# Attention scores from 32-row tiles with zero products between them, causal maxima masked on VectorE, ScalarE tables loaded by hand

## The chip, the cores and the metric

The kernel runs on the 8 cores of one Trainium2 chip; each core computes one sequence of the batch and none waits for another. The metric is the device time of the slowest core in microseconds, as the median of several executions. Cores 0 to 3 are one die, cores 4 to 7 the other. Granted clock means the share of its full speed that TensorE was granted: its two levels are 2.4 GHz (1.0) and 1.2 GHz (0.5), and a mean lies between them.

## What is computed

Four layers, each an attention followed by a feed-forward or expert block, with a layer norm after each of the eight. Each core holds 512 positions of 128 channels. Layers 0, 1 and 3 have 16 heads of 8 channels and share the function that the change rewrites:

```python
# layer 0: rotary positions on half of each head, no mask
scores = jnp.einsum('bhqd,bhkd->bhqk', q, k) / jnp.sqrt(jnp.float32(DH))
attn = jax.nn.softmax(scores, axis=-1)
ctx = jnp.einsum('bhqk,bhkd->bhqd', attn, v)
# layer 1: causal, a bias linear in the distance, a temperature
att = jnp.einsum('bqhd,bkhd->bhqk', q, k) * scale
att = att / temperature
bias = jnp.where(causal[None, :, :], slopes[:, None, None] * rel[None, :, :], -jnp.inf)
w = jax.nn.softmax(att + bias[None, :, :, :], axis=-1)
# layer 3: rotary positions, causal
att = jnp.einsum('bhqd,bhkd->bhqk', q, k) * scale
att = jax.nn.softmax(jnp.where(causal[None, None], att, -jnp.inf), axis=-1)
```

## The kernel before

The program is eight stages in a row, called here by layer: attention L0, experts L0, attention L1, feed-forward L1, attention L2, experts L2, attention L3, experts L3. `attention_phase` is called for L0 (`a0`), L1 (`a1`) and L3 (`a3`). Each engine has a block written out by hand, and semaphores order the engines.

A head takes 32 rows: q and k are stored transposed with four heads below each other on the 128 partitions (a group; `NG` = 4 groups), in 32-row quadrants `R * j`. The 8 channels of a head stand there as a high part, a low part and a copy, so that one pass keeps fp32 accuracy. A pair is two heads of a group.

Each score matrix is computed twice. The first product (**M**, `max_fill`) has queries as the stationary operand, 128 queries by up to 512 keys in a bank; VectorE (DVE) reduces it to row maxima, which are written into a spare column of `q_cat`; four transposes and a copy on ScalarE (ACT) turn that into `q_shiftT`. The second product (**S**, `exp_fill`) has keys stationary and gives scores minus the maximum, transposed; ACT takes the exponential into a ring of `RING` buffers, and in the causal layers GpSimd (POOL) clears what is above the diagonal. The value product (**V chunk**, `times_v`, line 336) adds probabilities times values for the four heads of a group as four column tiles of 128 rows by 32 columns, `tile_position=(0, R * j)`.

Before the change a score product reads all 128 rows. To pick one head out, the keys stand in `k_maskT`, four copies per group in which the rows of the other heads are zero. For group 0 ACT and DVE make them by a multiplication with `head_mask`; for groups 1 to 3 POOL clears three buffers at the start of the phase (line 482) and SyncE (SP) copies the 32-row pieces by 12 DMAs (line 227), after which the same queue issues the loads of the next stage's weights.

The order on TensorE (PE) is a loop over slots. Slot s holds M number s, at four places a group's transposes or a pair's shift transposes, S number s - `LAG`, and a V chunk where `pv_at` says so. `a0` has 8 fills per pair, 64 in all, `LAG` 12; `a1` and `a3` have 6 per pair, 48 in all, `LAG` 10, and a fill may hold both heads of a pair. In the causal layers each M is followed by a bf16 product with `mask_qk` that adds the mask (line 302). M and S fills rotate through three banks each.

`keep_clock_up` (line 70) issues products of zeros, 512 columns each, where PE would wait. ACT's function tables are loaded by 12 automatic instructions, each ahead of the first use of another function.

## Time and profile before

| | us |
|---|---|
| median of 3 runs | 530.23 (526.73 to 530.55) |
| the profiled execution, its own time | 530.08 |
| its span (first to last instruction, slowest core, 7) | 528.4 |
| spans of the eight cores | 522.7 to 528.4 |
| die 0 / die 1, median of the cores' spans | 523.5 / 527.1 |
| mean granted clock of the cores | 0.900 to 0.914 |
| busy in the span: PE / DVE / ACT / POOL | 459.8 / 316.1 / 276.1 / 183.8 |

The span is 1.7 us less than the execution's own time; what lies around it is not an instruction of an engine. PE is busy for 87% of the span. Busy time of a matmul in the profile is modelled and runs beyond its streaming time, so two neighbouring records overlap; what a product costs PE is read from one start to the next. By stage: to 27.5 us the start of attention L0, to 93.7 its slots, to 104.0 its end; to 187.0 experts L0; to 200.6 the start of attention L1, to 255.3 its slots, to 265.0 its end; to 310.0 feed-forward L1; to 331.0 attention L2; to 365.0 experts L2; to 375.5 the start of attention L3, to 437.2 its slots, to 448.0 its end; then experts L3.

### The profile page before, as it was taken

How to read it: one execution, taken by the hardware profiler on the slowest of the kernel's cores; microseconds unless marked ns; L12 is line 12 of the kernel's file. 1: busy time of each engine (PE TensorE's matmuls, PEld its weight loads, DVE VectorE, ACT ScalarE, POOL GpSimd, SP SyncE). 2: the span in 40 equal slices, each digit the busy share in tenths (PEclk: the TensorE clock that was granted, in tenths of full speed). 3: DMA queues.
4: the chain of work that ended last, by engine and by line, in shares of the span. 5: the costliest groups of instructions: out<-in, count | busy, mean ns of one | idle time of the engine just before them, and what ended most of it. 6: DMA issues, size and time to landing. Idle time of an engine off the chain costs nothing. (4 is left out here: it accounts for less than half of the span.)

```text
span 528.4 us, 8756 instructions; the slowest of 8 cores (522.7 to 528.4 us)
## 1 busy us (share of the span) xinstructions
PE 459.8 (87%) x2284; PEld 290.3 (55%) x2284; DVE 316.1 (60%) x633; ACT 276.1 (52%) x508; POOL 183.8 (35%) x214
## 2 busy tenths in 40 slices
PE   5779999798999779998878989888799998789993
PEld 2555444364677547655457645554676554556662
DVE  4677773367999656664352145663665513696985
ACT  1167767276875227656276212651475551955761
POOL 6240000047798242023233010444422230253660
PEclk9789999977999988999999998788788888869997
DMA  3016900000000001700000020000055000000000
GB/s 90 0 44 188 306 33 0 1 1 2 1 1 0 2 0 44 232 6 1 1 2 1 1 76 0 1 1 0 11 180 191 1 2 1 1 0 2 0 2 20
DMA packets 7847, 19.10 MB, mean 36 GB/s; under 512 B 2516, under 2 KB 5088, under 8 KB 7160
## 3 DMA queue, kind: packets, MB, share of 16 engines
q1 hardware_dynamic: 7364, 17.82, 11.1%
q10 hardware_dynamic: 436, 0.73, 0.6%
q8 instruction: 21, 0.34, 0.3%
q14 instruction: 26, 0.21, 0.1%
HBM read 15.92 MB, written 0.26 MB: 31 GB/s over the span
## 5 line engine op out<-in xcount | busy, mean ns | idle before, releaser
L612 DVE TENSOR_REDUCE a_maxima<-a_banks 128x1 f32<-128x512 f32 (+1 forms) x160 | 96.9, 634 | 48.9 <-PE a_banks L302 33.9
L468 ACT ACTIVATE a_probs<-a_banks 128x512 f32<-128x512 f32 (+2 forms) x160 | 82.4, 569 | 39.4 <-PE a_banks L278 36.4
L278 PE MATMUL a_banks<-a_k_maskT,a_qT 128*128 128x512 f32 (+1 forms) x192 | 73.5, 413 | 3.0 <-DVE a_maxima L612 1.8
L278 PE MATMUL a_banks<-a_q_shiftT,a_k_maskT 128*128 128x512 f32 (+1 forms) x192 | 68.1, 398 | 3.0 <-ACT a_q_shiftT L462 2.4
L278 PEld LDWEIGHTS a_banks<-a_k_maskT,a_qT 128*128 128x128 f32 x192 | 39.3, 207 | 30.5 <-issue 29.3
L514 POOL TENSOR_SCALAR_AFFINE_SELECT a_probs<-a_probs 128x128 f32<-128x128 f32 (+1 forms) x84 | 27.4, 330 | 77.6 <-ACT a_probs L468 76.4
L1530 POOL TENSOR_TENSOR m_hid_lo<-m_gelu,m_hid_hi 128x512 fp32r<-128x512 f32 x23 | 32.7, 1438 | 37.2 <-DVE m_hid_hi L1582 21.9
L336 PE MATMUL a_banks<-a_probs,v_heads 128*32 128x512 f32 (+3 forms) x384 | 41.0, 518 | 1.0 <-POOL a_probs L514 1.0
L278 PEld LDWEIGHTS a_banks<-a_q_shiftT,a_k_maskT 128*128 128x128 f32 x192 | 36.2, 203 | 8.6 <-issue 7.1
L1007 POOL TENSOR_TENSOR m_up<-m_gate,m_up 128x512 f32<-128x512 f32 x21 | 29.8, 1425 | 7.4 <-ACT m_gate L988 7.4
L302 PE MATMUL a_banks<-mask_qk_sb,ident_b_sb 128*128 128x128 bf16 x128 | 30.4, 242 | 0.0
L1503 ACT ACTIVATE m_gelu<-m_hid_bank,m_b_sb 128x512 f32<-128x512 f32 x32 | 21.7, 684 | 14.1 <-PE m_hid_bank L700 10.4
L999 POOL TENSOR_TENSOR m_w_lo<-weights,m_w_hi 128x384 fp32r<-128x384 f32 x20 | 25.1, 1264 | 11.4 <-ACT m_w_hi L939 6.6
L517 POOL TENSOR_TENSOR a_rstd<-a_var_eps,neg_half 128x4 f32<-128x4 f32 x3 | 3.1, 1023 | 74.4 <-DVE a_var_eps L63 74.4
L698 PE MATMUL m_out_bank<-m_hid_hi,m_w_hi 128*128 128x512 f32 x51 | 22.2, 435 | 7.4 <-POOL m_hid_lo L1530 3.3
L73 PE MATMUL a_banks<-zeros 128*128 128x512 bf16 x100 | 27.3, 409 | 0.3 <-PEq L2065 0.3
L241 PE MATMUL a_banks<-ident_sb,q_cat 128*128 128x128 f32 x144 | 24.4, 297 | 3.1 <-DVE a_qk_tmp L602 3.1
L1040 DVE TENSOR_TENSOR m_hid_lo<-m_up,m_hid_hi 128x512 fp32r<-128x512 f32 x22 | 24.2, 1108 | 0.9 <-ACT m_hid_hi L962 0.9
L962 ACT ACTIVATE m_hid_hi<-m_up 128x512 fp32r<-128x512 f32 x22 | 13.9, 631 | 15.0 <-PE m_out_bank L700 12.4
L241 PEld LDWEIGHTS a_banks<-ident_sb,q_cat 128*128 128x128 f32 x144 | 18.0, 152 | 5.5 <-issue 5.1
L462 ACT ACTIVATE a_q_shiftT<-a_banks 128x512 fp32r<-128x512 f32 x24 | 14.4, 602 | 12.5 <-PE a_banks L241 12.1
L699 PE MATMUL m_out_bank<-m_hid_lo,m_w_hi 128*128 128x512 f32 x51 | 20.9, 409 | 0.0
(366 smaller groups left out, 1000.1 us busy)
## 6 DMA issues: line engine op xcount, KB each, us to landing
weights<-in_m_w SPq DMA_DIRECT2D x1, 4224.0 KB, 16.5
...
```

What stands on the lines that cost most here:

```text
L73: nc.tensor.matmul(bank, const["zeros"][:, 0:P], const["zeros"][:, :], start=True, stop=True)
L241: m = nc.tensor.transpose(by_tile(bank)[:, t, :], tiles[t], ident[:, :])
L278: return nc.tensor.matmul(out, lhs, rhs, start=True, stop=not mask_follows)
L302: m = nc.tensor.matmul(bank[:, at + t * P:at + k_len[t]], ident_b[:, :], mask_qk[:, :], start=False, stop=True)
L336: m = nc.tensor.matmul(banks[R * j:R * j + R, ACC, S - lens[kt]:S], v_heads[:, kt, g * HG + j, :], probs[:, n % RING, i * lens[kt]:(i + 1) ...
L468: nc.scalar.activation(probs[:, n % RING, 0:len(some) * lens[kt]], banks[:, st_bank[n], 0:len(some) * lens[kt]], ACT.Exp, scale=exp_scale) ...
L514: nc.gpsimd.affine_select(first, first, pattern=[[0, len(some)], [1, P]], compare_op=ALU.is_ge, fill=0.0, base=0, channel_multiplier=-1).t ...
L612: V.tensor_reduce(maxima[pair % 2][:, t, first:first + len(some)], banks[:, S1[n % 3], 0:len(some) * k_len[t]].rearrange("p (j k) -> p j k ...
L999: nc.gpsimd.tensor_tensor(w_parts[1][:, k % WRING, :], raw[:, k, :], w_parts[0][:, k % WRING, :], ALU.subtract).then_inc(w_lo_pool, 1)
L1007: nc.gpsimd.tensor_tensor(up[k % RING][:, :], gate[k % RING][:, :], up[k % RING][:, :], ALU.mult).then_inc(gated_done, 1)
L1040: V.tensor_tensor(hid[k % HRING][1][:, :], up[k % RING][:, :], hid[k % HRING][0][:, :], ALU.subtract).then_inc(hid_lo, 1)
L1530: nc.gpsimd.tensor_tensor(lo[:, :], gelu[i][:, :], hi[:, :], ALU.subtract).then_inc(lo_by_pool, 1)
```

## The change

- The masked keys go. Scores are products of 32 rows (`tile_position=(R * j, 0)`) straight from `kT` and `qT`. With `k_maskT` go POOL's clearing, the 12 DMAs, the multiplications by `head_mask`, that input and a third set of transposes for group 0; DVE copies the first keys, ACT the first queries at once.
- A fill holds one head. In the causal layers a head has three fills: keys 512; 384 and 128; 256 (M), and the like for S. The number of fills stays.
- Every slot begins with a product of zeros, 128 by 128 rows and columns by 256 columns in bf16; in the first `LAG` slots, where there is no S, it is two of 384.
- The causal mask of M is added on DVE, ahead of the row maxima. The mask products on S in the first pairs of L1 stay on PE.
- V chunks: in L0 still 16, at least four slots apart; in the causal layers three per group. `RING` is 20.
- SP issues the later loads at once at the start of the phase.
- Tables: nine `preload_act_table` at chosen places instead of the 12 automatic ones. At the start of the program there are 7 zero products instead of 13.

The diff, cut to its core (in the elided parts: semaphores, the same preload line at the other stages, names):

```diff
-        lens = [S - P * kt if causal else S for kt in range(NT)]
-        k_len = [P * (t + 1) if causal else S for t in range(NT)]
-
-
-
-        def fills_of(pair):
-            a, b = (HG // 2 * (pair % 2) + i for i in range(2))
+
+
+
+        def max_blocks():
             if not causal:
-                return [(t, (j,)) for j in (a, b) for t in range(NT)], [(kt, (j,)) for kt in range(NT) for j in (a, b)]
-            return ([(3, (a,)), (2, (a,)), (3, (b,)), (2, (b,)), (1, (a, b)), (0, (a, b))],
-                    [(0, (a,)), (0, (b,)), (1, (a,)), (1, (b,)), (2, (a, b)), (3, (a, b))])
+                return [[(t, 0, S)] for t in range(NT)]
+            return [[(3, 0, S)], [(2, 0, 3 * P), (0, 3 * P, P)], [(1, 0, 2 * P)]]
+
+        def exp_blocks():
+            if not causal:
+                return [[(kt, 0, 0)] for kt in range(NT)]
+            return [[(0, 0, 0)], [(1, 0, P), (3, 3 * P, 3 * P)], [(2, 0, 2 * P)]]
 
         PAIRS = 2 * NG
-        MAX, EXP = ([(pair, *fill) for pair in range(PAIRS) for fill in fills_of(pair)[i]] for i in range(2))
+        EXP_BLOCKS = exp_blocks()
+        CHUNKS = len(EXP_BLOCKS)
+        MAX = [(pair, j, blocks) for pair in range(PAIRS) for j in range(2) for blocks in max_blocks()]
+        EXP = [(pair, j, c) for pair in range(PAIRS) for c in range(CHUNKS) for j in range(2)]
+        MAX, EXP = ([(pair, 2 * (pair % 2) + j, what) for pair, j, what in fills] for fills in (MAX, EXP))
         NF = len(MAX)
...
-        TRANSPOSE_AT = (4, 7, 9) if not causal else (4, 6, 7)
+        TRANSPOSE_AT = (7, 9, 10) if not causal else (6, 7, 9)
+
+        IDLE_ALONE, IDLE_BOTH, IDLE_TAIL = (384, 384), (256,), (256,)
...
-        kT = [sb(f"kT{g}", [P, S], F32R) for g in range(1, NG)]
-        k_maskT = [sb(f"k_maskT{g}", [P, HG, S], F32R) for g in range(NG)]
+        kT = [sb(f"kT{g}", [P, S], F32R) for g in range(NG)]
...
-        RING = 16
+        RING = 20
...
-        pv_at = {(g, kt): last_exp(g, kt) + (6 if last_exp(g, kt) + 3 >= TAIL else 4 if causal else 3)
-                 for g in range(NG) for kt in range(NT)}
-        out_at = [pv_at[g, NT - 1] + 1 for g in range(NG)]
+
+        pv_at = {}
+        for g in range(NG):
+            for c in range(CHUNKS):
+                there = exp_of(g, c, HG - 1)
+                pv_at[g, c] = there + (6 if there + 3 >= TAIL else 4 if causal else 3)
+                if c and g < NG - 1:
+                    pv_at[g, c] = max(pv_at[g, c], pv_at[g, c - 1] + 4)
+        out_at = [pv_at[g, CHUNKS - 1] + 1 for g in range(NG)]
         back_at = [out_at[g] + (4 if out_at[g] + 4 < TAIL else 7) for g in range(NG)]
...
-            sp.wait_ge(rows_cleared, 1)
-            for g in range(1, NG):
-                sp.wait_ge(kT_ready, g)
-                for j in range(HG):
-                    rows = slice(R * j, R * (j + 1))
-                    sp.dma_start(k_maskT[g][rows, j, :].bitcast(FP32), kT[g - 1][rows, :].bitcast(FP32)).then_inc(rows_copied[g - 1], 16)
...
-                if g == 0:
-                    transposes(K_COPY_BANK, stacked(k_cat, g), k_copy_psum)
...
-            def scores(out, j, keys_first, g, q_src, q_at, k_at, mask_follows):
-
-                k, q = k_maskT[g][:, j, k_at], q_src[:, q_at]
-                lhs, rhs = (k, q) if keys_first else (q, k)
-                return nc.tensor.matmul(out, lhs, rhs, start=True, stop=not mask_follows)
+
+            def rows_of(j):
+                return slice(R * j, R * (j + 1))
+
+            def idle(bank, cols):
+
+                if cols:
+                    nc.tensor.matmul(bank[:, 0:cols], const["zeros"][:, 0:P], const["zeros"][:, 0:cols], start=True,
+                                     stop=True)
 
...
-                pair, t, some = MAX[n]
+                pair, j, blocks = MAX[n]
                 g = pair // 2
                 if n % (2 * NU) == 0:
                     pe.wait_ge(qT_ready, g + 1)
-                    if g:
-                        pe.wait_ge(rows_copied[g - 1], 16 * HG)
-                    else:
-                        pe.wait_ge(projection_read, 1)
-                        pe.wait_ge(masked_by_act, 1)
-                if g == 0 and 1 in some:
-                    pe.wait_ge(masked_by_dve, 1)
-                if n == NU:
-                    pe.wait_ge(masked_by_act, 3)
+                    pe.wait_ge(*((kT_ready, g) if g else (first_kT_ready, 1)))
+                if n == 0:
+                    pe.wait_ge(projection_read, 1)
                 if n >= len(S1):
                     pe.wait_ge(max_done, n - len(S1) + 1)
                 bank = banks[:, S1[n % 3], :]
-                for i, j in enumerate(some):
-                    at = i * k_len[t]
-                    m = scores(bank[:, at:at + k_len[t]], j, False, g, qT[g], slice(t * P, (t + 1) * P),
-                               slice(0, k_len[t]), mask_follows=causal)
-                    if causal:
-                        m = nc.tensor.matmul(bank[:, at + t * P:at + k_len[t]], ident_b[:, :], mask_qk[:, :],
-                                             start=False, stop=True)
+                for cols in IDLE_ALONE if n < LAG else IDLE_BOTH:
+                    idle(bank, cols)
+                for t, at, keys in blocks:
+                    m = nc.tensor.matmul(bank[:, at:at + keys], qT[g][rows_of(j), t * P:(t + 1) * P],
+                                         kT[g][rows_of(j), 0:keys], start=True, stop=True, tile_position=(R * j, 0))
                 m.then_inc(s1_psum, 1)
 
             def exp_fill(n):
-                pair, kt, some = EXP[n]
+                pair, j, c = EXP[n]
...
-                for i, j in enumerate(some):
-                    at = i * lens[kt]
-                    bank = banks[:, st_bank[n], at:at + lens[kt]]
-                    m = scores(bank, j, True, g, q_shiftT[pair % 2], slice(S - lens[kt], S), slice(kt * P, (kt + 1) * P),
-                               mask_follows=masked_on_pe(n))
+                    pe.wait_ge(kT_ready, NG - 1)
+                bank = banks[:, st_bank[n], :]
+                if n + LAG >= NF:
+                    for cols in IDLE_TAIL:
+                        idle(bank, cols)
+                for kt, at, col in EXP_BLOCKS[c]:
+                    m = nc.tensor.matmul(bank[:, at:at + S - col], kT[g][rows_of(j), kt * P:(kt + 1) * P],
+                                         q_shiftT[pair % 2][rows_of(j), col:S], start=True, stop=not masked_on_pe(n),
+                                         tile_position=(R * j, 0))
                     if masked_on_pe(n):
-                        m = nc.tensor.matmul(bank[:, 0:P], mask_qk[:, :], ident_b[:, :], start=False, stop=True)
+                        m = nc.tensor.matmul(bank[:, at:at + P], mask_qk[:, :], ident_b[:, :], start=False, stop=True)
                 m.then_inc(st_psum, 1)
...
-            def mask_keys(j):
-                return nc.scalar.activation(k_maskT[0][:, j, :], banks[:, K_BANK[0], :], ACT.Copy,
-                                            scale=head_mask[:, j:j + 1])
...
-            for j in (2, 3):
-                mask_keys(j).then_inc(masked_by_act, 1)
...
-            for g in range(1, NG):
-                m = nc.gpsimd.memset(k_maskT[g][:, :, :].bitcast(FP32), 0.0)
-            m.then_inc(rows_cleared, 1)
...
-            dve.wait_ge(*const["head_mask_loaded"])
-            dve.wait_ge(k_copy_psum, 1)
-            V.tensor_scalar(k_maskT[0][:, 1, :], banks[:, K_COPY_BANK, :], head_mask[:, 1:2], None,
-                            ALU.mult).then_inc(masked_by_dve, 1)
+            dve.wait_ge(kT_psum, 1)
+            V.tensor_copy(kT[0][:, :], banks[:, K_BANK[0], :]).then_inc(first_kT_ready, 1)
...
+            def mask_diagonal(n):
+                for t, at, keys in MAX[n][2]:
+                    last = at + keys
+                    if t == 2:
+
+                        blocks = banks[:, S1[n % 3], last - P:last + P].rearrange("p (b k) -> p b k", b=2)
+                        m = V.tensor_tensor(blocks, blocks, mask_qk[:, :].unsqueeze(1).to_broadcast([P, 2, P]), ALU.add)
+                    elif t:
+                        m = V.tensor_tensor(banks[:, S1[n % 3], last - P:last], banks[:, S1[n % 3], last - P:last],
+                                            mask_qk[:, :], ALU.add)
+                m.then_inc(masked, 1)
+
+            if causal:
+                dve.wait_ge(s1_psum, 1)
+                mask_diagonal(0)
             for n in range(NF):
-                pair, t, some = MAX[n]
-                first = some[0] % 2
-                dve.wait_ge(s1_psum, n + 1)
-                V.tensor_reduce(maxima[pair % 2][:, t, first:first + len(some)],
-                                banks[:, S1[n % 3], 0:len(some) * k_len[t]].rearrange("p (j k) -> p j k", j=len(some)),
-                                AX.X, ALU.max).then_inc(max_done, 1)
+                pair, j, blocks = MAX[n]
+                if causal and n + 1 < NF:
+
+                    dve.wait_ge(s1_psum, n + 2)
+                    mask_diagonal(n + 1)
+                dve.wait_ge(masked if causal else s1_psum, n + 1)
+                for t, at, keys in blocks:
+                    m = V.tensor_reduce(maxima[pair % 2][:, t, j % 2:j % 2 + 1], banks[:, S1[n % 3], at:at + keys], AX.X,
+                                        ALU.max)
+                m.then_inc(max_done, 1)
                 if n % NU == NU - 1:
                     heads_here = slice(2 * pair, 2 * pair + 2)
                     dve.drain()
@@ -979,6 +982,7 @@
             convert_picks(1)
             for k in range(EARLY + 4, WRING):
                 split_hi(k)
+            nc.scalar.preload_act_table(ACT.Silu)
...
                 split_hi(k)
+            nc.scalar.preload_act_table(ACT.Silu)
             ahead = 0
...
-                keep_clock_up(nc, idle_bank[:, :], const, 13)
+                keep_clock_up(nc, idle_bank[:, :], const, 7)
```

How PE's order moves in the slots of attention L0, second pair. `k_maskT1` and `kT1` are the keys of group 1, `q_shiftT1` the queries of the pair with their maxima in. Before:

```order
L278 MATMUL a0_banks<-a0_k_maskT1,a0_qT1 128x512
L278 MATMUL a0_banks<-a0_q_shiftT1,a0_k_maskT0 128x512
L278 MATMUL a0_banks<-a0_k_maskT1,a0_qT1 128x512
L241 MATMUL a0_banks<-ident_sb,q_cat 128x128 x4
L278 MATMUL a0_banks<-a0_q_shiftT1,a0_k_maskT0 128x512
```

And now:

```order
L277 MATMUL a0_banks<-zeros 128x256
L294 MATMUL a0_banks<-a0_kT1,a0_qT1 128x512
L316 MATMUL a0_banks<-a0_q_shiftT1,a0_kT0 128x512
L277 MATMUL a0_banks<-zeros 128x256
L294 MATMUL a0_banks<-a0_kT1,a0_qT1 128x512
L243 MATMUL a0_banks<-ident_sb,q_cat 128x128 x4
L316 MATMUL a0_banks<-a0_q_shiftT1,a0_kT0 128x512
```

Each slot has gained a product of zeros on the whole array (L277, L243 and V chunks use 128 rows, L294 and L316 32). Counted over each stage from its first score product to its last V chunk, places where two neighbours differ in the shape of their tile were 25 in each of the three stages and are 178 in L0, 148 in L1 and 139 in L3.

PE in attention L1, where M has blocks of the causal shape. Before:

```order
L278 MATMUL a1_banks<-a1_k_maskT2,a1_qT2 128x512
L302 MATMUL a1_banks<-mask_qk_sb,ident_b_sb 128x128
L241 MATMUL a1_banks<-ident_sb,q_cat 128x128 x4
L278 MATMUL a1_banks<-a1_q_shiftT1,a1_k_maskT1 128x256 x2
L278 MATMUL a1_banks<-a1_k_maskT2,a1_qT2 128x384
L302 MATMUL a1_banks<-mask_qk_sb,ident_b_sb 128x128
L278 MATMUL a1_banks<-a1_q_shiftT1,a1_k_maskT1 128x128 x2
```

And now:

```order
L277 MATMUL a1_banks<-zeros 128x256
L294 MATMUL a1_banks<-a1_kT2,a1_qT2 128x512
L316 MATMUL a1_banks<-a1_q_shiftT1,a1_kT1 128x256
L333 MATMUL a1_banks<-a1_probs,v_heads 32x512 x4
L277 MATMUL a1_banks<-zeros 128x256
L294 MATMUL a1_banks<-a1_kT2,a1_qT2 128x384
L294 MATMUL a1_banks<-a1_kT2,a1_qT2 128x128
```

The mask products are gone, the zero products have come.

DVE at the start of the slots of attention L1. Before:

```order
L593 TENSOR_SCALAR a1_k_maskT0<-a1_banks,head_mask_sb 128x512
L612 TENSOR_REDUCE a1_maxima0<-a1_banks 128x1 x4
L612 TENSOR_REDUCE a1_maxima0<-a1_banks 128x2 x2
L620 COPY q_cat<-a1_maxima0 128x4x2
L612 TENSOR_REDUCE a1_maxima1<-a1_banks 128x1 x4
```

And now:

```order
L578 CAST a1_kT0<-a1_banks 128x512
L600 TENSOR_TENSOR a1_banks<-a1_banks,mask_qk_sb 128x128
L598 TENSOR_TENSOR a1_banks<-a1_banks,mask_qk_sb 128x256
L615 TENSOR_REDUCE a1_maxima0<-a1_banks 128x1
L600 TENSOR_TENSOR a1_banks<-a1_banks,mask_qk_sb 128x128
L615 TENSOR_REDUCE a1_maxima0<-a1_banks 128x1 x2
```

The mask of the next fill is added ahead of the maxima of this one, so DVE waits for M number n + 1 before it reduces number n.

## Rows read from the trace of the kernel before

**Rows 1.** Busy time by stretch (start:end, us, PE, PEld, DVE, ACT, POOL, PEclk, DMA), core 7

```profile
27.50:93.70 66.20, 60.66 (x324) 33.11 (x324) 43.10 (x79) 45.57 (x87) 5.70 (x7) 0.97 0.39 114
...
200.60:255.30 54.70, 51.39 (x405) 33.82 (x404) 31.04 (x63) 34.71 (x72) 15.02 (x39) 0.99 0.24 69
...
375.50:437.20 61.70, 57.59 (x388) 37.84 (x388) 31.03 (x63) 35.73 (x72) 19.06 (x52) 0.80 0.25 82
```

**Rows 2.** Timeline of PE: an 8-row product between 128-row ones (start, us)

```profile
134.93 0.39 PE L699 MATMUL m_out_bank<-m_hid_lo,m_w_hi 128*128 128x512 f32 x1
135.16 0.40 PE L700 MATMUL m_out_bank<-m_hid_hi,m_w_lo 128*128 128x512 f32 x1
135.48 0.50 PE L887 MATMUL m_c_bank<-m_coefT_hi,m_pick 8*128 8x512 f32 x1
135.83 0.38 PE L887 MATMUL m_c_bank<-m_coefT_lo,m_pick 8*128 8x512 f32 x1
136.14 0.50 PE L698 MATMUL m_g_bank<-m_xT_hi,m_w_hi 128*128 128x512 f32 x1
136.48 0.39 PE L699 MATMUL m_g_bank<-m_xT_lo,m_w_hi 128*128 128x512 f32 x1
```

**Rows 3.** Timeline of PE: zero products

```profile
117.71 1.46 PE L73 MATMUL m_out_bank<-zeros 128*128 128x512 bf16 x6
119.11 0.48 PE L887 MATMUL m_c_bank<-m_coefT_hi,m_pick 8*128 8x512 f32 x1
```

**Rows 4.** Timeline of PE: attention L0, around a value chunk

```profile
50.28 0.40 PE L278 MATMUL a_banks<-a_q_shiftT,a_k_maskT 128*128 128x512 f32 x1
50.60 1.07 PE L336 MATMUL a_banks<-a_probs,v_heads 128*32 128x512 f32 x8
51.60 0.50 PE L278 MATMUL a_banks<-a_k_maskT,a_qT 128*128 128x512 f32 x1
51.94 0.40 PE L278 MATMUL a_banks<-a_q_shiftT,a_k_maskT 128*128 128x512 f32 x1
```

**Rows 5.** Groups of PEld: line op out<-in xcount | busy us, mean ns

```profile
L278 PEld LDWEIGHTS a_banks<-a_k_maskT,a_qT 128*128 128x128 f32 x192 | 39.3, 207 | 30.5 <-issue 29.3
...
L73 PEld LDWEIGHTS a_banks<-zeros 128*128 128x128 bf16 x100 | 10.3, 103 | 10.4 <-issue 4.4
```

**Rows 6.** Timeline of PE: attention L1, around a causal mask

```profile
226.79 0.40 PE L278 MATMUL a_banks<-a_k_maskT,a_qT 128*128 128x512 f32 x1
...
227.07 0.42 PE L278 MATMUL a_banks<-a_q_shiftT,a_k_maskT 128*128 128x384 f32 x1
227.33 0.60 PE L241 MATMUL a_banks<-ident_sb,a_outT 128*128 128x128 f32 x4
```

**Rows 7.** Groups of DVE by form, 200 to 252 us (attention L1)

```profile
L612 DVE TENSOR_REDUCE a_maxima<-a_banks 128x1 f32<-128x512 f32 x16 | 11.0, 690 | 3.9 <-PE a_banks L302 3.6
L612 DVE TENSOR_REDUCE a_maxima<-a_banks 128x1 f32<-128x384 f32 x16 | 8.9, 555 | 4.5 <-PE a_banks L302 4.5
...
L612 DVE TENSOR_REDUCE a_maxima<-a_banks 128x2 f32<-128x256 f32 x8 | 3.4, 424 | 1.4 <-PE a_banks L302 1.1 <-issue 0.3
...
L602 DVE TENSOR_TENSOR a_qk_tmp<-a_banks,a_r_sum 128x128 f32<-128x128 f32 x2 | 0.6, 292 | 0.1
```

**Rows 8.** Timeline of POOL and DVE, 9.1 to 18.2 us

```profile
10.47 5.29 POOL L482 MEMSET a_k_maskT<- 128x2048 f32 x3
...
10.63 5.78 DVE L532 TENSOR_SCALAR a_x_in<-x_sb,a_norm,a_rstd 128x128 f32<-128x128 f32 x4 [1.27 <-POOL a_rstd L480]
```

**Rows 9.** Timeline of DVE, 97 to 127 us

```profile
102.29 1.12 DVE L636 TENSOR_SCALAR x_sb<-a_qk_rot,a_mean_var,a_rstd 128x128 f32<-128x128 f32 x4 [1.29 <-POOL a_rstd L517]
```

**Rows 10.** Timeline of DVE and PE, 188 to 195 us

```profile
189.32 2.90 DVE L540 TENSOR_SCALAR a_b_part<-a_b_part,ident_sb 2x384 f32<-2x384 f32 x1
...
193.06 0.71 PE L354 MATMUL a_banks<-a_b_parts,ones_row 2*128 2x256 f32 x4 [1.87 <-DVE a_b_parts L542]
```

**Rows 11.** Chain that ended last (start, us, engine, line)

```profile
454.18 1.28 ACT L1503
```

89 lines of the change are left out of this document (42 added, 47 removed).

## The prediction

> **What bounds the kernel now.** I read the busy time by stretch first. In the slots of the three changed stages PE is busy for 60.66 of 66.20 us (L0), 51.39 of 54.70 (L1) and 57.59 of 61.70 (L3), DVE for 43, 31 and 31, ACT for 46, 35 and 36 [rows 1]. So PE sets the pace there, with gaps of 5.5, 3.3 and 4.1 us in all. The granted clock is 0.97 and 0.99 in L0 and L1 (nearly always the 2.4 GHz level) and 0.80 in L3, where part of the time is spent at 1.2 GHz. What the change gives PE to do or takes from it therefore goes nearly one to one into the time, as long as no other engine comes up to PE's length. Outside these stages the change touches only the table loads.
>
> PE's records overlap, so I price by the step from one start to the next. Between equals a product of 512 columns takes 0.23, as from 134.93 to 135.16 [rows 2].
>
> **Part by part.**
>
> *Changes of tile shape.* The one mixed stretch of this trace that looks like the new slots is a 128-row product, two of 8 rows (a 32-row tile), and 128 rows again: from 135.16 to 136.48 is 1.32 us for four steps that are 0.92 between equals [rows 2]. Two changes cost 0.40, 0.20 each. Column tiles are a second witness: from 50.28 to 51.94 is 1.66 us for an S, a V chunk and an M [rows 4]. The eight records of the chunk come in two sets of four that run side by side, and each set streams its 512 columns twice: by a step of 0.215 the chunk is 0.86. Less that and two steps of 0.23, 0.34 is left for two changes, 0.17 each. I take 0.20, which is the like case, with 0.17 as the lower row. In the order such changes go from 25 to 178 in the slots of L0 (+153), to 148 in L1 (+123) and to 139 in L3 (+114): +390. That is 153 x 0.20 = 30.6 us, 123 x 0.20 = 24.6 us, and in L3 at its lower mean clock (a factor of 1.15, since part of the cost is a wait that need not follow the clock; 1/0.80 = 1.25 would be its most) 114 x 0.20 x 1.15 = 26.2 us. This is the largest term, and the whole forecast rests on it.
>
> *Products of zeros.* Six of 512 columns start at 117.71 and the next product at 119.11: with 0.1 of that for the change of shape, 0.217 each [rows 3]; I use 0.215. L0 has 25,600 columns of them in its slots, which is 50 x 0.215 = 10.8 us; L1 and L3 have 19,968 columns, 39 x 0.215 = 8.4 us, in L3 at 0.80 of the clock 10.5. A change into a product of zeros must load weights too, and these load in 103 ns, those of a score in 207 [rows 5]. Where the load isn't hidden this gives back 0.09 at each of the 76, 58 and 54 changes into zeros: -6.8, -5.2, and -5.9 in L3. That is an assumption about what the 0.20 is made of: its bounds are 0 and these figures.
>
> *M and S side by side.* M and S are now often in different row quadrants: 40 pairs of neighbours in L0, 20 in each causal stage. No row of the trace has two row tiles in flight. Its column tiles do run side by side, four within one step [rows 4]. Between no overlap (0) and full overlap (0.22) I take half: -0.11 x 40 = -4.4, -2.2, and -2.7 in L3. The Trainium skill, "TensorE: Matmul & The Clock Gate", Part 3 on packing small matmuls, says that products in distinct row groups run at the same time, with 3.07 times the speed for four of 32 rows. By that rule this term would be double, and the sum some 9 us lower; no run here has shown it yet.
>
> *Causal masks leave PE.* From 226.79 to 227.33 is 0.54 us for an M of 512, its mask and an S of 384 [rows 6]; 512 and 384 columns at 0.23 for 512 are 0.40, so the mask costs at most 0.14, at least the 0.055 of its 128 columns. I take 0.11: 64 masks of M in each causal stage, -7.0 in L1, -8.7 at L3's clock. The third set of four transposes at each start goes too, -0.6 once in each (L0's I count; the others lie beside waits).
>
> *The masks on DVE.* The maxima of a head take 690, 555, about 290 (128 columns, as in L602) and 424 ns; the masks add one of 256 columns, about 424, and two of 128, 292 each [rows 7]: 2.97 us a head, 47.5 for 16, with copies and outputs 51 us. PE has then 70 to 78 us to do in these stages, which covers it. If the cover were gone (below), DVE would set the pace.
>
> *Gaps.* PE waits less when its own line is longer. Of the gaps of 5.5, 3.3 and 4.1 us two thirds go: -3.7, -2.2, -2.7. The rest are the waits at a stage's first maxima and in its tail.
>
> Sums: L0 30.6 + 10.8 - 6.8 - 4.4 - 0.6 - 3.7 = +25.9. L1 24.6 + 8.4 - 5.2 - 7.0 - 2.2 - 2.2 = +16.4. L3 26.2 + 10.5 - 5.9 - 8.7 - 2.7 - 2.7 = +16.7. Together +59. The first slots of L0 follow a start with 6 fewer products of zeros, and I add 3 us for slots at the lower clock (0 to 6; no row has it). Slots: **+62**.
>
> *What the starts give back.* In L0 POOL clears three buffers from 10.47 to 15.76, and the four DVE subtractions beside it take 5.78 us [rows 8]; four of the same form without POOL take 1.12 [rows 9]. PE waits for them, so -4.4 of the 4.66. In L1 an operation of 2 partitions by 384 takes 2.90 us beside the same clearing, and PE waits 1.87 for what follows [rows 10]: -2.2 with what else is freed there. L3 has no such bias step: 0. DVE's copy of the first keys and ACT's earlier copy of the queries cut the chain of masked copies by one to two ACT operations: -0.5 a stage, -1.5 in all.
>
> *Table loads.* One is 1.28 us, here on the chain that ended last [rows 11]. Of the 12, ten stand at the head of work that PE waits for; by hand they come while ACT waits. Bounds: half of them already hidden, -5; all ten, -12.8. I take -10, since nearly each is followed by an operation that PE needs. Starts and tables: **-18**.
>
> *Costed at nothing.* The 12 row DMAs go, and with them the waits behind which SP issued the next stage's weight loads; these arrive sooner, which nobody needs. They may collide with the first parameter loads: 0 to +5. V chunks later by a slot or more: the ring of 20 covers it. Six exponentials of a pair instead of wider ones: the number of fills is the same, so ACT stays at 46 and 36 us.
>
> Against the profiled execution: 530.1 + 62 - 18 = **574 us**. The median of the runs is 530.2, so nothing has to be carried over.
>
> **The rivals.**
>
> *A: the shapes change for nearly nothing (faster).* If the array need not be emptied between 32-row products and zeros, or if the neighbours overlap so far that it is hidden, the 81.4 us of changes fall away. L0's slots are then 66.2 + 25.9 - 30.6 = 61.5. In L1 and L3 PE would need 46.5 and 52, and DVE becomes the bound with its 51 us plus its waits for M number n + 1, some 55 in each stage. Together 171 against 182.6, so 530 - 11 - 18 + 3 = **505 us**. For it: neighbours of the same tile shape are free, the products of 8 rows behind each other too. Against it: both kinds of change in the trace, rows 2 and 4, cost 0.17 to 0.20, and I found none that is cheaper. It decides from a change that costs under 0.10: there the result is 574 - 41 = 533, no difference.
>
> *B: half of the changes is hidden.* A change may cost 0.10 to 0.15 where a product of zeros, with its short load of weights, is on one side, as nearly all the new ones have. Beyond the 0.09 that I have taken off, that gives **533 to 553 us**.
>
> *C: the clock falls.* The 32-row products fill a quarter of the array, and L3 has already a granted clock of 0.80 with full products [rows 1]. If 49 of the 245 us that the slots then take were granted 1.2 GHz, they take twice as long: **623 us**. For it: L3. Against it: the zeros in each slot, and L0 and L1 at 0.97 and 0.99 today.
>
> *D: the change doesn't do what it says.* Without the emptied array the zeros are mere work; that case is within A and B.
>
> **How the numbers follow.** The forecast (a change costs 0.17 to 0.20, clock as now) gets 0.64, with its own range from 553 to 600; B 0.12; A 0.11, since rows speak against it but they are few and none has the new form; C 0.13. The predicted time is the forecast's, 574. The range leaves out A and the lower end of B, and the end of C: 535 to 623. A measurement of this kernel can tell about 1% from no change. Faster by over 1%: A and a sliver of B, 0.12. Within 1%: 525 to 535, 0.05. Slower: 0.83.
>
> **What the changed profile would show.** (1) Slots of L0 about 92 us long, of L1 71, of L3 78, with PE busy throughout; (2) a step of 0.3 us or more at each change between L277 and L294 or L316, where it is now 0.23 between scores; if steps there are as short as the columns alone, A holds. (3) M and S starting within some ns of each other where their quadrants differ, if the overlap is full. (4) DVE idle for over 20 us in the slots of L1; if its idle time is near nothing, it has become the bound. (5) The first product of scores in L0 5 us sooner, L532 near 1.1 us. (6) A granted clock as before; 0.7 or less in the slots is rival C. (7) No table load in front of an operation that PE waits for. The forecast is wrong above all if the price of a change, read off two places, isn't the price of the new form.

## The result, and the profile after

The changed kernel takes 661.88 us (median of 4 runs, 658.81 to 665.11) against 530.07; the ratio is 1.250 with an interval from 1.242 to 1.259. I had forecast 574 with a range up to 623: the sign is right, the size is not. (The chip has a slower state, in which the cores of a die show a lower granted clock and take some per cent longer; it widens some ranges below, and the ratios leave such executions out.) The profiled execution has spans of 651.3 to 657.2 us, and a mean granted clock of 0.756 to 0.765 on every core, where before it was 0.900 to 0.914.

The same view as [rows 1], of the changed kernel on its slowest core, 2. The first line is the first 17 us of the slots of L0, the second the rest of them, then the slots of L1 and of L3. The columns are span of the stretch, busy time of PE, PEld, DVE, ACT and POOL, granted clock, share of the DMA engines and GB/s.

```profile
19.20:36.30 17.10, 17.10 (x79) 8.36 (x78) 11.17 (x19) 8.04 (x16) 5.46 (x7) 0.99 0.66 225
36.30:144.60 108.30, 105.24 (x333) 36.09 (x332) 35.66 (x61) 41.23 (x70) 0.00 (x0) 0.51 0.00 1
251.80:354.20 102.40, 100.11 (x408) 48.55 (x406) 43.81 (x126) 35.41 (x68) 15.12 (x39) 0.57 0.02 6
467.00:565.60 98.60, 96.34 (x391) 47.22 (x390) 43.70 (x126) 35.83 (x69) 19.04 (x51) 0.57 0.06 25
```

The slots of L0 take 125.4 us (66.2 before), those of L1 102.4 (54.7) and of L3 98.6 (61.7): 326 against 183 us, 144 more. All the loss is there; the remaining stages have become 15 us shorter. PE is busy nearly throughout, as forecast, but at a granted clock of 0.99 for 17 us only and at 0.51 from 36.3 us on: TensorE works at 1.2 GHz. In L1 and L3 it is 0.57. DVE is busy for 36 of 108 us.

PE's timeline in L0 while the clock was still 2.4 GHz (start in us, modelled duration):

```profile
33.40 0.49 PE L294 MATMUL a_banks<-a_kT,a_qT 32*128 32x512 f32 x1
33.40 0.49 PE L316 MATMUL a_banks<-a_q_shiftT,a_kT 32*128 32x512 f32 x1
33.83 0.28 PE L277 MATMUL a_banks<-zeros 128*128 128x256 bf16 x1
34.04 0.49 PE L294 MATMUL a_banks<-a_kT,a_qT 32*128 32x512 f32 x1
34.04 0.50 PE L316 MATMUL a_banks<-a_q_shiftT,a_kT 32*128 32x512 f32 x1
34.48 0.28 PE L277 MATMUL a_banks<-zeros 128*128 128x256 bf16 x1
```

And after it had fallen:

```profile
42.98 0.39 PE L277 MATMUL a_banks<-zeros 128*128 128x256 bf16 x1
43.31 0.79 PE L294 MATMUL a_banks<-a_kT,a_qT 32*128 32x512 f32 x1
43.31 0.79 PE L316 MATMUL a_banks<-a_q_shiftT,a_kT 32*128 32x512 f32 x1
44.03 0.39 PE L277 MATMUL a_banks<-zeros 128*128 128x256 bf16 x1
```

At full clock a slot takes 33.40 to 34.04, 0.64 us, at half clock 42.98 to 44.03, 1.05 us. Before, M and S took 0.46 together. M and S begin in the same instant: these products in different row quadrants overlap fully.

### The profile page after: what moved, and what is told of

The parts are those of the page before. It is cut to its first block and busy times, and to the rows that moved or that the text cites. A ratio compares the mean times of both kernels' runs of the same rounds, so it can differ in the third digit from the quotient of the medians.

```text
span 657.2 us, 9000 instructions; the slowest of 8 cores (651.3 to 657.2 us)
## 1 busy us (share of the span) xinstructions
PE 595.0 (91%) x2362; PEld 316.5 (48%) x2362; DVE 338.8 (52%) x761; ACT 276.5 (42%) x496; POOL 167.1 (25%) x205
## 5 line engine op out<-in xcount | busy, mean ns | idle before, releaser
L456 ACT ACTIVATE a_probs<-a_banks 128x512 f32<-128x512 f32 (+1 forms) x160 | 88.6, 555 | 115.8 <-PE a_banks L316 104.8
L615 DVE TENSOR_REDUCE a_maxima<-a_banks 128x1 f32<-128x512 f32 x192 | 102.8, 551 | 57.3 <-PE a_banks L294 56.7
L316 PE MATMUL a_banks<-a_q_shiftT,a_kT 32*128 32x512 f32 (+1 forms) x192 | 109.5, 598 | 2.1 <-ACT a_q_shiftT L450 2.1
L294 PE MATMUL a_banks<-a_kT,a_qT 32*128 32x512 f32 x192 | 109.6, 602 | 0.0
L277 PE MATMUL a_banks<-zeros 128*128 128x256 bf16 (+1 forms) x224 | 80.7, 386 | 4.5 <-ACT a_qT L419 2.2
L294 PEld LDWEIGHTS a_banks<-a_kT,a_qT 32*128 32x128 f32 x192 | 47.8, 267 | 42.7 <-issue 40.6
L333 PE MATMUL a_banks<-a_probs,v_heads 128*32 128x512 f32 (+3 forms) x384 | 65.1, 796 | 0.0
L277 PEld LDWEIGHTS a_banks<-zeros 128*128 128x128 bf16 x224 | 21.9, 106 | 82.5 <-issue 81.3
L316 PEld LDWEIGHTS a_banks<-a_q_shiftT,a_kT 32*128 32x128 f32 x192 | 51.6, 279 | 17.1 <-issue 15.2
L600 DVE TENSOR_TENSOR a_banks<-a_banks,mask_qk_sb 128x128 f32<-128x128 f32 x64 | 19.0, 297 | 48.4 <-PE a_banks L294 48.4
L243 PE MATMUL a_banks<-ident_sb,q_cat 128*128 128x128 f32 x144 | 34.5, 387 | 2.9 <-DVE a_qk_tmp L586 2.9
L243 PEld LDWEIGHTS a_banks<-ident_sb,q_cat 128*128 128x128 f32 x144 | 24.0, 198 | 9.9 <-issue 9.8
```

The source lines that it names most:

```text
L243: m = nc.tensor.transpose(by_tile(bank)[:, t, :], tiles[t], ident[:, :])
L277: nc.tensor.matmul(bank[:, 0:cols], const["zeros"][:, 0:P], const["zeros"][:, 0:cols], start=True, stop=True)
L294: m = nc.tensor.matmul(bank[:, at:at + keys], qT[g][rows_of(j), t * P:(t + 1) * P], kT[g][rows_of(j), 0:keys], start=True, stop=True, tile ...
L316: m = nc.tensor.matmul(bank[:, at:at + S - col], kT[g][rows_of(j), kt * P:(kt + 1) * P], q_shiftT[pair % 2][rows_of(j), col:S], start=True ...
L333: m = nc.tensor.matmul(banks[R * j:R * j + R, ACC, col:S], v_heads[:, kt, g * HG + j, :], probs[:, exp_of(g, c, j) % RING, at:at + S - col ...
L456: nc.scalar.activation(probs[:, n % RING, 0:width], banks[:, st_bank[n], 0:width], ACT.Exp, scale=exp_scale).then_inc(exp_done, 1)
```

## The experiments

Slots and clocks by run, as the median of the eight cores of the profiled execution (slots in us, granted clock behind):

| run | slots L0 | slots L1 | slots L3 | time, us |
|---|---|---|---|---|
| before | 66.2, 0.97 | 54.4, 1.00 | 60.0, 0.81 | 530 |
| changed | 125.2, 0.58 | 102.2, 0.57 | 98.7, 0.57 | 662 |
| e1, no zeros | 97.0, 0.54 | 85.9, 0.53 | 79.2, 0.53 | 600 |
| e6, 512 columns of zeros | 114.2, 0.75 | 96.5, 0.68 | 86.0, 0.76 | 642 |
| e3, 1024 columns | 105.1, 0.99 | 97.0, 0.81 | 92.6, 0.83 | 643 |
| e2, 128 rows, 256 columns | 71.2, 1.00 | 62.4, 0.91 | 62.9, 0.89 | 541 |
| e5, 128 rows, no zeros | 66.6, 1.00 | 60.0, 0.93 | 59.7, 0.94 | 523 |
| e4, zeros in free quadrants | 90.1, 0.85 | 116.3, 0.55 | 111.4, 0.59 | 671 |
| e7, these twice | 99.5, 0.84 | 120.7, 0.59 | 123.4, 0.54 | 701 |

Runs e1 to e4, e6 and e7 are one execution each, so a few us of their times mean nothing; the others are medians. 

**e1: no zeros.**

```diff
-        IDLE_ALONE, IDLE_BOTH, IDLE_TAIL = (384, 384), (256,), (256,)
+        IDLE_ALONE, IDLE_BOTH, IDLE_TAIL = (), (), ()
```

> The changed kernel without its products of zeros in the slots (all three lists empty); everything else as in it, the 32-row tiles too. Theory 1: the clock falls because products of 32 rows leave most of the array still; without the whole-array zeros the granted clock in the slots stays at 0.5 or comes closer to it (0.50 to 0.55), while the shape changes go, so a slot is some 0.7 us instead of 1.05; slots of L0 about 80 us, L1 and L3 about 75 each; total 560 us. Theory 2: the clock falls because PE stands still at the many changes of shape; with these gone it is granted 0.95 or more, DVE paces the slots, L0 58, L1 and L3 56 each, total 503 us.

599.8 us, longer than either theory had it. The slots of L0, L1 and L3 on core 0, columns as above:

```profile
19.90:117.00 97.10, 91.74 (x324) 37.75 (x324) 43.40 (x78) 45.92 (x85) 5.16 (x6) 0.56 0.12 39
218.50:304.10 85.60, 77.92 (x340) 43.07 (x340) 43.44 (x126) 34.68 (x69) 15.04 (x39) 0.54 0.01 2
416.20:495.80 79.60, 72.01 (x324) 41.70 (x324) 43.22 (x126) 34.92 (x69) 19.68 (x52) 0.53 0.07 26
```

With most changes of shape gone (PE's timeline has 51, 77 and 46 left of 178, 148 and 139) the clock is lower still, 0.53 to 0.56. Theory 2, that the standing still at shape changes lowers it, falls. The zeros and their changes cost 64 us in all at the low clock: they do not pay for themselves.

The run also shows that the fall needs no M and S side by side. On core 2 PE runs only M's and transposes of the array's full size up to the first S at 32.90 us, and the clock is already 0.50 from 22 to 24 us:

```profile
22.00:24.00 2.00, 2.00 (x6) 1.15 (x6) 2.00 (x4) 0.00 (x0) 2.00 (x2) 0.50 0.94 304
```

```profile
20.94 2.55 PE L294 MATMUL a_banks<-a_kT,a_qT 32*128 32x512 f32 x4 [0.18 <-DVE a_maxima L615]
...
32.90 0.46 PE L316 MATMUL a_banks<-a_q_shiftT,a_kT 32*128 32x512 f32 x1 [0.62 <-ACT a_q_shiftT L450]
```

**e2: scores over 128 rows.**

```diff
-                    m = nc.tensor.matmul(bank[:, at:at + keys], qT[g][rows_of(j), t * P:(t + 1) * P],
-                                         kT[g][rows_of(j), 0:keys], start=True, stop=True, tile_position=(R * j, 0))
+                    m = nc.tensor.matmul(bank[:, at:at + keys], qT[g][:, t * P:(t + 1) * P],
+                                         kT[g][:, 0:keys], start=True, stop=True)
```

and the like for S. The factor in the exponential becomes 1e-3.

> The changed kernel with its score products over all 128 rows (the sum over the four heads of a group in place of one head's scores, and a smaller factor in the exponential, so the output is not the reference's); the number and columns of products, the zeros, the masks on DVE stay. No change of shape but at the V chunks. Both theories: granted clock 0.95 or more in the slots of L0 and L1, slots of L0 73 us (66.2 of before + 10.8 of zeros - gaps), L1 54 and L3 60; total 520 to 530 us. If it stays near 0.5 here too, the zeros or the masks on DVE are to blame and both theories fall.

541.5 us. The three stages on core 2, a core whose clock did not fall in L1:

```profile
19.50:90.70 71.20, 67.44 (x412) 34.02 (x410) 43.85 (x78) 45.61 (x85) 5.57 (x7) 1.00 0.17 55
192.50:252.20 59.70, 52.12 (x408) 34.46 (x406) 42.08 (x126) 33.37 (x68) 14.94 (x39) 1.00 0.01 2
363.20:424.20 61.00, 52.45 (x392) 34.05 (x390) 42.20 (x126) 33.90 (x69) 19.16 (x52) 0.98 0.08 31
```

Apart from the factor in the exponential only the row count of the score products differs from the changed kernel, and with it what follows from it: no changes of shape at the zeros, and no M beside an S. The clock is back at 0.98 to 1.00; L0's slots are 71.2 us, forecast 73. So the form of the scores is the cause, not zeros, masks, ring or tables. The other values aren't it either: the kernel before computes the right ones with 128-row products at 0.97 [rows 1]. And e1 speaks against the changes of shape and against M beside S. L1 takes 59.7, not 54, which e5 explains. On four cores the clock fell to 0.81 in experts L0 and in L1, and these made the 541.

**e3 and e6: more columns of zeros.**

```diff
+        IDLE_ALONE, IDLE_BOTH, IDLE_TAIL = (512, 512), (512, 512), (512, 512)    # e3
+        IDLE_ALONE, IDLE_BOTH, IDLE_TAIL = (384, 384), (512,), (512,)            # e6
```

> The changed kernel with two zero products of 512 columns in each slot instead of one of 256. Theory 1 in the form that the share of whole-array work counts: two thirds of the slot's columns now use the whole array, the clock recovers to 0.9 or more, a slot is 0.43 (zeros) + 0.43 + the changes' rest = 0.98 us where it was 1.05: slots of L0 115 us, L1 95, L3 95; total 645 us, no slower than the changed kernel although it does more. If the 32-row products alone decide, however much stands between them, the clock stays at 0.5, a slot is 1.75 us and the total 770 us. Theory 2 (time lost at changes): the number of changes is the same but the slot longer; clock in between.

> The changed kernel with 512 columns of zeros in a slot instead of 256: the dose between the changed kernel (granted clock 0.58 in L0, 0.56 in L1) and the run with 1024 (0.97 and 0.85). If the share of the array at work decides gradually, the clock is 0.65 to 0.85 in L0 and the total between 640 and 665 us, no clear loss against 662 although 39 + 50 + 39 products' worth of columns are added. If it is a matter of shape alone: 0.55 and some 725 us.

642.95 and 642.41 us. L0, L1 and L3 of e3 on core 2, then L0 and L1 of e6 on core 0:

```profile
20.50:124.80 104.30, 100.18 (x467) 34.34 (x474) 46.85 (x78) 47.61 (x84) 5.16 (x6) 1.00 0.11 38
229.20:311.70 82.50, 79.23 (x448) 35.00 (x454) 43.71 (x126) 34.47 (x67) 15.14 (x39) 1.00 0.02 9
424.80:510.90 86.10, 82.98 (x431) 36.37 (x438) 43.70 (x126) 35.52 (x69) 19.12 (x51) 0.91 0.05 20
```

```profile
19.50:126.30 106.80, 101.89 (x405) 36.79 (x410) 46.59 (x78) 48.58 (x85) 5.40 (x7) 0.81 0.12 38
230.40:325.50 95.10, 90.84 (x401) 42.42 (x406) 44.24 (x126) 34.39 (x67) 14.90 (x39) 0.69 0.00 1
```

More work, less time than the changed kernel: with 0, 256, 512 and 1024 columns of whole-array products in a slot the mean clock of L0 is 0.54, 0.58, 0.75 and 0.99. The first step is only apparent. The changed kernel, e3 and e6 all have 768 columns or more in each of the first 12 slots, and those ran at 0.99 in the changed kernel. From 40 us to the end of L0's slots the median clock of the cores is 0.53, 0.51, 0.69 and 0.99: the 256 columns of the change gave back nothing, 512 a part and 1024 nearly all. The cores of one run differ widely (0.62 to 0.77 with 512 in this stretch; 0.74 to 1.00 with 1024 in L1), so the middle values are rough. e3 also gives the price of a shape change where the clock is full, from PE's timeline on core 2:

```profile
35.23 0.50 PE L294 MATMUL a_banks<-a_kT,a_qT 32*128 32x512 f32 x1
35.23 0.49 PE L316 MATMUL a_banks<-a_q_shiftT,a_kT 32*128 32x512 f32 x1
35.66 0.60 PE L277 MATMUL a_banks<-zeros 128*128 128x512 bf16 x2
36.19 0.50 PE L294 MATMUL a_banks<-a_kT,a_qT 32*128 32x512 f32 x1
```

From 35.23 to 36.19 is 0.96 us; the 1536 columns that are streamed (M and S at once, 512, and 1024 of zeros) are 0.65 at 0.215 for 512. The two changes cost 0.31, 0.16 each. The changed kernel's slot of 0.64 us with 768 columns (0.32) gives 0.16 too.

**e4 and e7: zeros side by side with the scores.**

```diff
+            def idle_rows(slot):
+                ...
+                for bank, i in zip(ZERO_BANKS, [i for i in range(HG) if i not in used]):
+                    m = nc.tensor.matmul(banks[:, bank, :], const["zeros"][rows_of(i), 0:P],
+                                         const["zeros"][rows_of(i), :], start=True, stop=True, tile_position=(R * i, 0))
```

> The changed kernel with its whole-array zeros of 256 columns replaced, from the slot after LAG on, by two zero products of 512 columns in the two row quadrants that neither M nor S uses, each into a PSUM bank of its own (M and S have two banks each for it instead of three). All four quadrants work side by side and the shape changes only at V chunks and transposes. Theory 1, now that the runs without zeros and with 1024 columns of zeros spoke for it (the share of the array that works decides the clock): granted clock 0.9 or more; a slot takes PE some 0.3 us, so DVE paces with 0.69 in L0, and with 51 us in L1 and L3; slots about 60 us in each of the three; total 505 to 515 us. If instead the 32-row form itself lowers the clock however full the array is: clock 0.55, slots 95, 85 and 80 us, total 600 us.

> The run with zeros in the two free row quadrants, with each of these products issued twice: 1024 columns in two quadrants beside M and S, no more changes of shape. If the share of the array at work decides, wherever its columns come from: the clock of L1 and L3 rises from 0.51-0.62 to 0.75 or more, their slots from 115 and 110 us to 90 or less, the total to 610 us. If 32-row products cannot hold the clock: 0.5 to 0.6 again, slots no shorter, total 670 us or more.

671.1 and 700.9 us. L0 and L1 of e4 on core 1, then of e7 on core 4:

```profile
19.30:115.00 95.70, 88.89 (x473) 38.30 (x472) 45.09 (x78) 46.84 (x85) 5.35 (x7) 0.79 0.13 42
219.20:338.30 119.10, 100.01 (x453) 50.05 (x452) 44.59 (x126) 34.54 (x67) 14.88 (x39) 0.51 0.02 6
```

```profile
19.60:116.10 96.50, 90.84 (x599) 39.52 (x598) 45.57 (x78) 46.88 (x85) 5.39 (x7) 0.88 0.14 46
218.00:338.70 120.70, 105.12 (x547) 48.32 (x546) 44.56 (x126) 34.91 (x68) 14.97 (x39) 0.59 0.02 8
```

In L0 the clock is clearly higher than without zeros (0.85 and 0.84 against 0.54; from 40 us on 0.86 and 0.83 against 0.53, so it isn't the first slots, which keep their whole-array zeros here), in L1 and L3 it is hardly so (0.54 to 0.59 against 0.53), although e7 gave PE twice as many of these columns. So my wider theory, that it only matters how much of the array works and not in which form, fell in the causal stages. Their slots also became longer than in e1. A part of that is that M and S had two PSUM banks instead of three: on the cores shown PE waits 11.3 us for maxima in front of the M's of L1 in e4, 3.7 in e1. What differs between L0 and the causal stages here (waits for DVE, shorter blocks, mask products) I did not separate; that stays open.

**e5: 128 rows and no zeros.** The edits of e1 and e2 together.

> The run with 128-row scores again (sum over four heads, a smaller factor in the exponential, so not the reference's output), now without any zero product in the slots: what is left of the change is the masks on DVE, one head per fill and the spacing of the V chunks. If the zeros' columns were all that made that run's slots 71.2, 59.7 and 61 us at full clock: 64 us in L0 (6 to 7 less), 53 in L1 and L3. Rival: in L1 and L3 DVE with its masks is the bound, and they stay at 58 to 60.

522.9 us (3 runs, 522.65 to 538.58). L0 and L1 on core 1, and under it groups of L1 by form (busy us, mean ns, idle time before them and who ended it):

```profile
18.90:85.40 66.50, 60.37 (x324) 32.11 (x324) 44.09 (x78) 44.01 (x85) 5.79 (x7) 1.00 0.22 68
189.40:249.00 59.60, 49.75 (x340) 33.29 (x340) 41.62 (x126) 33.63 (x69) 14.94 (x39) 0.94 0.01 2
```

```profile
L599 DVE TENSOR_TENSOR a_banks<-a_banks,mask_qk_sb 128x128 f32<-128x128 f32 x32 | 9.3, 292 | 4.9 <-PE a_banks L294 4.9
...
L294 PE MATMUL a_banks<-a_kT,a_qT 128*128 128x512 f32 x16 | 7.7, 480 | 3.9 <-DVE a_maxima L614 2.9 <-ACT a_qT L418 0.6
...
L597 DVE TENSOR_TENSOR a_banks<-a_banks,mask_qk_sb 128x256 f32<-128x256 f32 x16 | 6.9, 432 | 4.9 <-PE a_banks L294 4.9
```

L0 is 66.5 us at a clock of 1.00; the kernels with the old fills take 64 at that clock. L1 stays at 59.6 us with or without zeros, so the zeros were hidden there, and it is 5 us longer than the old 54.4, though DVE is busy for 42 of 60. The waits go both ways: masks wait for the next M (4.9 us twice), M's of 512 wait for maxima (2.9). The rival's time is right (59.6 in its 58 to 60) and its reason only in part: DVE is not full. The waits fit a chain of M, mask of the next fill and maxima that paces L1; masks, one head per fill and the places of the V chunks were not tried one by one, so that is not shown.

**b1, b2, b3: the start and the tables on the kernel before.**

```diff
+            if has_bias:
+                pool.wait_ge(bias_ready, 1)
             for g in range(1, NG):
                 m = nc.gpsimd.memset(k_maskT[g][:, :, :].bitcast(FP32), 0.0)
```

b2 is this edit, b1 the nine table loads as in the change, b3 both. What was expected of b1, of b2, of b2 in five rounds and of b3, in this order:

> The kernel before with the nine table loads by hand alone. By my term -10 us at a like clock. The run with both edits gave the same median as before while its cores at the higher clock had spans of 501 us, so: on cores with a like clock in a stage, attention L2 and experts L2 together and experts L0 shorter by 2 to 4 us each, the start of L0 by 1.3; the slowest core 525 to 530 us all the same, since the clock of some core falls in experts L0 or attention L1.

> The kernel before with POOL's clearing behind the bias step in L0 and L1 alone. DVE's four subtractions at 1.1 us instead of 5.78, start of L0 4 to 4.6 us shorter, start of L1 2 us shorter; 523 us if the clock's course stays as it was, 530 if it gives that back.

> The kernel before with POOL's clearing behind the bias step, timed in five rounds: 523 to 524 us, ratio 0.989 (0.985 to 0.994). If the two fast times of the first look were luck and the clock takes the gain back as with both edits: 529 us, ratio 1.0.

> The kernel before, with two things: the nine table loads by hand of the changed kernel, and POOL's clearing of the masked keys put behind the bias step in L0 and L1. Scores, masks and slots as before. From my terms: -10 (bounds -5 to -12.8) for the tables and -4.4 - 2.2 for the clearing: 513 us, so a ratio of 0.968. Rival: most tables were hidden already and the clearing now delays POOL's copies: 522 us or more, ratio 0.985.

b1: 535.56 us (3 runs, 519.70 to 538.36), too few and too far apart to judge. In the profiled one (519.70), at a like clock in each stretch, experts L0 with the start of L1 go from 103.7 to 100.4 us, feed-forward L1 with what surrounds it from 63.0 to 59.8, experts L3 from 91.8 to 90.6: some 8 us. Nothing shows in attention L2 and experts L2 (49.3 before and 49.4 us for the longest stretch there) nor in the start of L0, where I had expected 2 to 4 and 1.3. b2: 523.7, and in five rounds 521.85, ratio 0.983 (0.977 to 0.989), less than 2%. On the median core the start of L0 goes from 26.5 to 22.2 us (23.2 in the second profile), as expected; the stretch with the start of L1 does not get shorter (105.2 and 105.8), where I had expected 2. b3: 529.88, ratio 1.001 (0.996 to 1.006): two gains together, and nothing. Its cores tell why. Experts L0 with the start of L1, and the slots of L1, first on core 0, then on core 2 of the same execution:

```profile
85.10:194.40 109.30, 100.17 (x380) 65.23 (x378) 72.22 (x140) 57.07 (x106) 58.58 (x48) 0.82 0.00 1
194.40:255.70 61.30, 58.75 (x405) 38.44 (x404) 31.71 (x63) 35.12 (x71) 14.97 (x39) 0.80 0.21 61
```

```profile
85.30:188.10 102.80, 89.70 (x373) 58.22 (x378) 76.00 (x140) 56.99 (x106) 61.65 (x48) 0.96 0.00 1
188.10:242.50 54.40, 51.39 (x404) 33.90 (x404) 30.92 (x63) 34.54 (x71) 14.99 (x39) 0.99 0.20 69
```

The same program takes 170.6 us on the one and 157.2 on the other: on core 0 (and core 1) the clock fell in experts L0 and was 0.80 through the slots of L1. Core 2 ended after 500.9 us, core 1 after 528.2, and the slowest core is the metric.

**b5 and b6: the fastest versions.**

```diff
                 act.wait_ge(scaled, k + 1)
+                if k == 0:
+                    nc.scalar.preload_act_table(ACT.Silu)
                 nc.scalar.activation(gate[k % RING][:, :], gate[k % RING][:, :], ACT.Silu).then_inc(silu_done, 1)
```

b5 is b3 with the first Silu table of experts L0 loaded there and not ahead of the loop. b6 is b5 with POOL's clearing in L1 split, as b2 shows that at the start of L1 it stands before POOL's copies. POOL, then PE, on core 0 of b2:

```profile
184.67 5.41 POOL L484 MEMSET a_k_maskT<- 128x2048 f32 x3 [5.65 <-DVE a_b_parts L544]
190.04 0.28 POOL L489 CAST q_cat<-a_qk_rot 128x128 fp32r<-128x128 f32 x1
```

```profile
190.81 1.09 PE L241 MATMUL a_banks<-ident_sb,k_cat 128*128 128x128 f32 x4 [1.84 <-POOL k_cat L489]
```

> POOL's clearing behind the bias step and the nine table loads by hand, but the first Silu table of experts L0 loaded where the automatic load was, right in front of its use. If the loss of both edits together came from experts L0 being driven harder (clock 0.82 on two cores there), experts L0 stays at 103 us and 0.95, attention L2 and feed-forward L1 keep their 3 us: 520 us, ratio 0.983. If the clock falls in experts L0 or attention L1 all the same: 529 us.

> The fastest kernel so far (clearing behind the bias step, tables by hand, the first Silu table in place) with POOL's clearing in L1 split: one of the three buffers behind the bias step, two behind POOL's copies. PE waited 1.84 us for these copies at the start of L1; that goes: 1.5 to 2 us less than 513.3, ratio to before 0.96. If the later clearing makes the rows of group 1 come too late: 513 us or more.

b5: 513.28 us, ratio 0.965 (0.960 to 0.970). b6: 513.00 us, ratio 0.967 (0.960 to 0.975). In b6 experts L0 with the start of L1 are 101.2 us instead of 103.7. As a whole the two ratios do not differ; b6's two shortest executions (503.39 and 505.69) are below b5's (509.66 and 510.56), but six and four executions on two chips do not settle 2 us. That the kernel with the load ahead of the loop takes 530 us and the one with it in place 513 is measured, each against the kernel before on its own chip. That the clock makes the difference is what the cores show (0.956 to 0.972 in b5, 0.857 to 0.969 in b3), and b1, with its load ahead of the loop on a third chip, has cores at 0.85 to 0.86 in its two long executions too. Why the clock falls in the one and not in the other stays open. Part of the gain of b5 and b6 is also clock: the slots of L3, which their edits leave alone, take 55.1 and 53.5 us on the median core, at 0.97 and 1.00, against 60.0 at 0.81 before. The slots of b6 on core 0:

```profile
21.20:85.10 63.90, 59.80 (x325) 32.25 (x324) 43.61 (x79) 44.98 (x87) 5.25 (x6) 0.99 0.40 118
186.70:241.10 54.40, 50.81 (x404) 33.54 (x404) 30.71 (x63) 34.64 (x71) 15.05 (x39) 1.00 0.21 69
353.80:407.30 53.50, 48.73 (x388) 32.18 (x388) 30.19 (x63) 34.75 (x71) 19.49 (x52) 1.00 0.28 95
```

## Why the prediction was wrong, point by point

**The price of a shape change: right.** Forecast 0.20, less 0.09 where the shorter weight load stands on one side of a pair, so 0.155 on average; measured 0.16 in two kernels. The single steps are 0.43 us into the zeros and 0.21 out of them, so the 0.3 at each change that I wanted to see holds only on average. The Trainium skill, "TensorEngine Tiling (Array Packing)", Key Properties, says that a change of tiling mode drains the engine. The trace agrees in that each change costs time, 0.16 us; that it is a drain it does not show.

**M and S side by side: too small.** I had taken half of the overlap; they start in the same instant wherever they are neighbours in different quadrants. The Trainium skill, "TensorE: Matmul & The Clock Gate", Part 3, says that products in distinct row groups run concurrently, and the rows at 33.40 and 34.04 agree. With full overlap my terms give a slot of 0.46 - 0.22 + 0.11 + 0.40 - 0.09 = 0.66; measured 0.64.

**The slots' own work: smaller than forecast.** At the two slots' ratio (0.64 to 1.05) the 108.3 us of L0 at half clock would be 66 us at the full one, so L0's slots would take 83 at full clock. In the same way, with the part of the time at half clock from the mean clock of 0.57, L1 would take 68 and L3 66. But the forecast held the clocks of before, 0.97 in L0 and 0.80 in L3. What these cost is in the rows: 66.2 us against 63.9 at 0.99 (b6) in L0, 61.7 against 53.5 at 1.00 (b6) in L3. By these ratios the slots would take 86, 68 and 76 us: +20, +13 and +14, together +47 where I had +59. All this is an estimate from these rows.

**The clock: this step failed.** The forecast held the clock "as now" (0.97, 0.99, 0.80) and gave 3 us for it; it is 0.58, 0.57 and 0.57, and of the 144 us that the slots gained some 97 are due to that, by the same estimate. Rival C named the mechanism, but with a fifth of PE's work at 1.2 GHz instead of some four fifths, and 0.13 of the chance. What I put against it, the zeros in each slot, is the point: 256 columns in a slot left the clock of L0 at 0.51 once the first slots were over, where e1 without any has 0.53. I also read L0's 0.97 before as a property of the stage, while e2 shows that it is one of the 128-row products in it. The mean of PE's busy share says nothing of this: it is 91% after and was 87% before, and in e5 PE is busy for 83% of L1's slots at 0.94, in e1 for 94% of L0's at 0.56.

The reading of L3's 0.80 was wrong too. I took it for a mixture of the two levels, 1.0 and 0.5. The same view in shorter stretches has one value nearly all the time, 0.81:

```profile
384.00:404.00 20.00, 19.90 (x136) 13.29 (x134) 12.80 (x24) 12.27 (x25) 5.04 (x16) 0.81 0.73 240
404.00:424.00 20.00, 18.54 (x126) 12.24 (x129) 11.87 (x26) 11.21 (x24) 5.90 (x18) 0.81 0.00 2
```

So a clock of 0.81 is held for 20 us and more, a third value beside the two levels, and rival C's argument "for it: L3" rested on another kind of fall than the one that came. Core 0 of b3 is at 0.81 too from 200 to 255 us. In L1 this value costs 7 us (61.3 against 54.4), in the changed kernel the fall to a mean of 0.57 costs some 34 (102.4 against the estimated 68). What brings the 0.81 on, no run here separates.

**DVE covers its masks: wrong in the reason, without effect here.** At half clock PE is far longer, so nothing showed. At full clock (e2) L1 is 5 us longer than before with DVE busy for 42 us in the slots, not 51: more likely through the order of the waits than through DVE's sum (e5).

**The starts: right in L0, not in L1.** L0's four subtractions beside POOL took 5.78 us [rows 8]; in the changed kernel:

```profile
8.38 1.11 DVE L518 TENSOR_SCALAR a_x_in<-x_sb,a_norm,a_rstd 128x128 f32<-128x128 f32 x4 [1.27 <-POOL a_rstd L469]
```

The start of L0 is 19.3 us instead of 27.5 on the slowest cores, 8 us less where I counted some 6 (6.6 less on the median core, 19.9 against 26.5). Experts L0 with the start of L1 are 107.2 against 106.9 on the slowest cores, 103.3 against 105.2 on the median core: nothing of the 2.2 us shows beyond the 3.3 that the tables alone gave there in b1.

**The tables: size about right, not all of it free.** b1 shows some 8 us where I took 10. One of the loads still stands on the chain that ended last, against my point 7 (the answer to [rows 11]):

```profile
580.90 1.28 ACT L1504
582.19 0.70 ACT m_gelu L1511
```

The load at 580.90 is directly behind the copy of the picks and in front of the first Gelu, so it only moved. All that lies outside the slots is 15 us shorter, forecast -18. But 4 of the 15 are the clock's: from the middle of attention L2 to the start of L3's slots the slowest cores take 53.4 us instead of 57.3, at 0.92 to 1.00 instead of 0.79 to 0.81. b1 gained nothing there, and b2, without the tables, has 52.7 at 0.96 to 1.00 in its second profile. That leaves some -11 for starts and tables.

**The sum.** 530 + 47 + 97 - 15 = 659, the time of the profiled run, where I had 530 + 59 + 3 - 18. The terms for the slots priced from rows held within 12 us together, with M and S side by side mis-sized by half; the clock, held constant with 3 us for it, cost 97.
